# The first loads of a mixture-of-experts layer: x in one transfer, two chunks' weights in one, and a second warm-up product

## The chip, the cores and the metric

The kernel runs on the eight cores of one Trainium2 chip, each with its own eighth of the batches and the same program. The metric is the device time of the slowest core, in microseconds (us), as the median over runs. A profiled execution also has a span, from the first instruction of a core to its last; the span is shorter than the device time by what lies around it.

## The reference, cut to what matters

```python
x = hidden_states                                  # 64 batches x 64 tokens x 256
s0 = relu(x @ swi[0]) @ swo[0]                     # shared expert 0 ("A" in the kernel)
s1 = relu(x @ swi[1]) @ swo[1]                     # shared expert 1 ("B")
eo = relu(x @ wi[label of the batch]) @ wo[label]  # one of 5 experts, chosen by each batch's label
gate_in = concatenate([eo[:, 0], s0[:, 0], s1[:, 0]])     # first token of each batch
w = softmax(relu(gate_in @ g1) @ g2)               # three weights for each batch
return x + eo * w[0] + s0 * w[1] + s1 * w[2]
```

Each wi is 256 x 1024 and each wo 1024 x 256, in float32. A core has 8 batches, so 512 tokens.

## The kernel before

x lies transposed in SBUF: two halves ("c" = 0 and 1) of 128 input features, each 128 partitions x 512 tokens. The hidden layer of 1024 is cut into eight chunks ("f"), and a chunk of A is one bank of 128 x 512.

Most products are made of three cheap ones. A float32 operand is split into an upper part in a shorter format and a lower part that is what is left over; upper x upper, lower x upper and upper x lower are added up (L314). ScalarE (ACT) makes the upper parts (`upper`, L574, and L599 for x), and VectorE (DVE) the lower ones (`lower`, L683, and L775 for x). To have something to do before the first split weights are ready, TensorE (PE) computes the first two chunks of A (`PLAIN = 2`) in plain float32 from the raw operands (L449). There are four such products, c = 0 for both chunks and then c = 1 for both; each is recorded as two matmuls and two weight loads, so eight records. Ahead of them stands one warm-up product of ones with ones (L442), recorded as two matmuls, whose result nobody reads.

Each engine runs its program in the order in which it is written, with waits on semaphores. SyncE (SP) issues the first loads in this order: the half c = 0 of x (256 KB, L224), the weights of chunks 0 and 1 for c = 0 (128 KB, L221), x for c = 1 (256 KB), the weights for c = 1 (128 KB), then three pieces of 256 KB with the rest of the weights wi of A, then wo of A in two halves, then small tables. ACT's queue issues the load of `meta`, the labels and tables from which DVE first works out which expert's weights each job needs (`count_labels` to `name_rows`, fifteen small instructions that end in L734). GpSimd (POOL) then gathers those weights (L261). Only after that chain DVE makes the lower parts of x and of the first piece of weights. The first split product, chunk 2 of A, waits for both.

PE's order after that is written by hand: chunks 2 to 7 of A, A's output products, the experts' units, expert B, the gate, and B's output. DVE and ACT have lists in matching order, at the end of their blocks.

Of the kernel before, what the change touches and what calls it, by code (L numbers as in the profile page):

```python
# [14 lines left out]
P = 128  # L15
CORES = 8
NB, S, D = 64, 64, 256
F, NE, NSH = 1024, 5, 2
B = NB // CORES
TOK = B * S  # L20
DC, FC = D // P, F // P
WCOL = DC * F
K3 = 1 + NSH
H = WCOL // 2
Q = H // 2
# [11 lines left out]
PLAIN = 2  # L37
# [2 lines left out]
GROUP = 32  # L40
GROUPS = P // GROUP
HIDS = 4
WARMUP = 1
FOUR = FC // 2

# [38 lines left out]

WIA_ENDS = (0, PLAIN * P, 2 * PLAIN * P, H, H + Q, WCOL)

def wiA_col(f, c):

    return (c * PLAIN + f) * P if f < PLAIN else (f * DC + c) * P

def build(nc):
    def dram(name, shape, dt=F32, kind="ExternalInput"):
        return nc.dram_tensor(name, shape, dt, kind=kind).ap()

    x_in = dram("x_in", [DC, P, TOK])  # L100
    meta_in = dram("meta_in", [P, B + T_COLS], I32)
    swi_in, swo_in = dram("swi_in", [NSH, P * WCOL]), dram("swo_in", [NSH, P * WCOL])
    wi_in, wo_in = dram("wi_in", [NE * P, WCOL]), dram("wo_in", [NE * P, WCOL])
# [7 lines left out]
    with ctx:  # L111
        def sb(name, shape, dt=F32):
            return ctx.enter_context(nc.sbuf_tensor(name, shape, dt))
# [4 lines left out]
        def sem(name):  # L118
            return ctx.enter_context(nc.semaphore(name))
# [3 lines left out]
        raw_A, raw_B = (raw[0], raw[1]), (raw[3], raw[7])  # L123
# [4 lines left out]
        home = [(w[:, 0, :], w[:, 1, :]) for w in both]  # L128

        x_raw = sb("x_raw", [P, DC, TOK])  # L130
# [33 lines left out]
        out_bank = [bank(f"out_bank{i}") for i in range(DC)]  # L164
        job_bank = [bank(f"job_bank{i}") for i in range(2)]

        x_loaded = [sem(f"x_loaded{c}") for c in range(DC)]
        wiA_loaded, woA_loaded = [sem(f"wiA_loaded{i}") for i in range(5)], [sem(f"woA_loaded{i}") for i in range(2)]
        wB_loaded = [sem("wiB_loaded"), sem("woB_loaded")]
        gathered = [[sem(f"wi{j}_gathered"), sem(f"wo{j}_gathered")] for j in range(JOBS)]  # L170
        meta_loaded, g_loaded, eye_loaded = sem("meta_loaded"), sem("g_loaded"), sem("eye_loaded")
# [17 lines left out]
        block = ctx.enter_context(nc.Block())  # L189

        PIECES = [(raw_A[0], *home[0], a, b) for a, b in zip(WIA_ENDS[2:-1], WIA_ENDS[3:])]
        for src, to in ((raw_A[1], home[1]), (raw_job[0][1], home[0]), (raw_job[1][1], home[1]), (raw_B[0], home[2]), (raw_B[1], home[0])):
            PIECES += [(src, *to, 0, H), (src, *to, H, WCOL)]
        A_WI, (A_WO, DUO1_WO, DUO2_WO, B_WI, B_WO) = 0, range(3, len(PIECES), 2)

        def block_of(w, a, b):

            return w[P * a:P * b].rearrange("(p n) -> p n", p=P)
# [10 lines left out]
        def batch_at(eng, place):  # L210

            return eng.value_load(batch_of[0:1, place:place + 1], min_val=0, max_val=B - 1)

        def by_batch(a, b):
            return a[:, :, :].rearrange("p c (t b) -> p c t b", b=B)[:, :, :, bass.ds(b, 1)].rearrange("p c t o -> p c (t o)")

        @block.sync
        def _(sp):
            def load_wiA(i):
                a, b = WIA_ENDS[i:i + 2]  # L220
                sp.dma_start(raw_A[0][:, a:b], block_of(swi_in[0], a, b)).then_inc(wiA_loaded[i], 16)  # L221

            for c in range(DC):
                sp.dma_start(x_raw[:, c, :], x_in[c]).then_inc(x_loaded[c], 16)  # L224
                load_wiA(c)
            load_wiA(2)
            load_wiA(3)
            load_wiA(4)
            for i in range(2):
                sp.dma_start(raw_A[1][:, i * H:(i + 1) * H], block_of(swo_in[0], i * H, (i + 1) * H)).then_inc(woA_loaded[i], 16)  # L230
            sp.dma_start(eye[:, :], eye_in).then_inc(eye_loaded, 16)
            sp.dma_start(fold[:, :], fold_in).then_inc(g_loaded, 16)

            sp.wait_ge(gathered[1][1], 16)
            sp.wait_ge(hid_full, T1_KEEP + 2)
            sp.dma_start(raw_B[0][:, :], block_of(swi_in[1], 0, WCOL)).then_inc(wB_loaded[0], 16)

            sp.wait_ge(gathered[4][1], 16)
            sp.wait_ge(w_lo_done, DUO1_WO + 2)  # L240
            sp.dma_start(raw_B[1][:, :], block_of(swo_in[1], 0, WCOL)).then_inc(wB_loaded[1], 16)
            sp.dma_start(g1_sb[:, :, :], g1_in.rearrange("p (j n) -> p j n", n=D)).then_inc(g_loaded, 16)
            sp.dma_start(g2_sb[:, :, :], g2_in.rearrange("p (m k) -> p m k", k=K3)).then_inc(g_loaded, 16)

            sp.wait_ge(hid_full, T2_KEEP + 2)
            sp.dma_start(x_tok, xt_in).then_inc(xt_loaded, 16)
            for u in range(4):
                sp.wait_ge(e_written[u], 16)
            sp.dma_start(e_out[:, :, :], e_rows.rearrange("(k p) d -> p k d", p=P)).then_inc(e_loaded, 16)
            for k in (2, 3):  # L250
                sp.wait_ge(out_done, 1 + k)
                sp.dma_start(out[k], acc[:, k, :]).then_inc(stored, 16)
            sp.wait_ge(stored, 16 * 3)

        @block.gpsimd
        def _(pool):
            pool.memset(ones[:, :], 1.0).then_inc(ones_done, 1)

            def gather(j, i):
                w = (wi_in, wo_in)[i]  # L260
                pool.indirect_dma_start(raw_job[j][i][:, :], None, w, bass.IndirectOffsetOnAxis(row_of[:, j:j + 1], 0)  # L261
                                        ).then_inc(gathered[j][i], 16)

            pool.wait_ge(rows_named, 1)
            for i in range(2):
                for j in UNIT_JOBS[TWINS1]:
                    gather(j, i)
            gather(0, 0)
            gather(0, 1)
            gather(1, 0)  # L270

            pool.wait_ge(x_loaded[0], 16)
            pool.wait_ge(x_loaded[1], 16)
            pool.wait_ge(placed, 1)
            for place in (0, 1, 2, 3, 6, 7):
                pool.tensor_copy(xs_raw[:, :, place * S:(place + 1) * S], by_batch(x_raw, batch_at(pool, place))).then_inc(xs_rest_done, 1)

            pool.wait_ge(hid_full, PLAIN)  # L280
            pool.wait_ge(w_lo_done, A_WI + 3)
            gather(1, 1)

            pool.wait_ge(w_lo_done, A_WO + 2)
            gather(4, 0)

            pool.wait_ge(hid_full, T1_KEEP + 2)
            gather(5, 0)

            pool.wait_ge(unit_done, TWINS1 + 1)  # L290
            gather(4, 1)
            gather(5, 1)

            pool.wait_ge(e_rows_named, 1)
            for u in range(4):
                pool.wait_ge(unit_copied, u + 1)
                to = bass.IndirectOffsetOnAxis(row_to[:, UNIT_PLACE[u] // 2:UNIT_PLACE[u] // 2 + 1], 0)
                pool.indirect_dma_start(e_rows, to, unit_out[u % 2][:, :], None).then_inc(e_written[u], 16)  # L299

        @block.tensor
        def _(pe):
# [137 lines left out]
            pe.wait_ge(ones_done, 1)  # L440
            for _ in range(WARMUP):
                pe.matmul(hid[HIDS - 1][:, :], ones[:, :], ones[:, 0:1].to_broadcast([P, 512]), start=True, stop=True)  # L442

            for c in range(DC):
                pe.wait_ge(x_loaded[c], 16)
                pe.wait_ge(wiA_loaded[c], 16)
                for f in range(PLAIN):
                    o = wiA_col(f, c)
                    mm = pe.matmul(hid[f][:, :], raw_A[0][:, o:o + P], x_raw[:, c, :], start=(c == 0), stop=(c == DC - 1),  # L449
                                   skip_group_check=True)  # L450
                    if c == DC - 1:
                        mm.then_inc(hid_full, 1)
# [87 lines left out]
        def _(act):  # L540
# [31 lines left out]
            def upper(k):  # L572
                src, hi, _, a, b = PIECES[k]
                act.activation(hi[:, a:b], src[:, a:b], ACT.Copy).then_inc(w_hi_done, 1)  # L574
# [19 lines left out]
            act.dma_start(meta[:, :], meta_in).then_inc(meta_loaded, 16)  # L594
            act.wait_ge(ones_done, 1)
            act.activation(warm[:, :], ones[:, 0:1], ACT.Exp).then_inc(warmed, 1)
            for c in range(DC):
                act.wait_ge(x_loaded[c], 16)
                act.activation(x_hi[:, c], x_raw[:, c], ACT.Copy).then_inc(x_hi_done, 1)  # L599
            for i in range(3):  # L600
                act.wait_ge(wiA_loaded[2 + i], 16)
                upper(A_WI + i)
            for f in range(4):
                relu_A(f)
# [58 lines left out]
        def _(dve):  # L663
# [16 lines left out]
            def lower(k):  # L680
                src, hi, lo, a, b = PIECES[k]
                dve.wait_ge(w_hi_done, k + 1)
                dve.tensor_tensor(lo[:, a:b], src[:, a:b], hi[:, a:b].bitcast(F32), ALU.subtract).then_inc(w_lo_done, 1)  # L683
# [209 lines left out]
```

## Time and profile before

| | us |
|---|---|
| device time, median of 3 runs | 90.62 (90.59 to 90.84) |
| device time of the profiled execution | 91.64 |
| its span, slowest core (core 2) | 89.5 |
| spans of the eight cores | 87.6 to 89.5 |
| PE busy | 83.2 (93%) |
| DVE, ACT, POOL busy | 42.4, 35.0, 20.7 |
| the four plain products on PE (L449) | 6.4 |

Times in the views count from a core's first instruction. A core's PE is busy nearly the whole span, and the chain of waits, which is followed back from the last instruction, is 91% PE. "PEld" is the weight load of TensorE; a weight load's own length and the distance from one to the next are exact where the end of a matmul is modelled.
### The profile page before, as it was taken

How to read it: one execution, taken by the hardware profiler on the slowest of the kernel's cores; microseconds unless marked ns; L12 is line 12 of the kernel's file. 1: busy time of each engine (PE TensorE's matmuls, PEld its weight loads, DVE VectorE, ACT ScalarE, POOL GpSimd, SP SyncE). 2: the span in 40 equal slices, each digit the busy share in tenths (PEclk: the TensorE clock that was granted, in tenths of full speed). 3: DMA queues.
4: the chain of work that ended last, by engine and by line, in shares of the span. 5: the costliest groups of instructions: out<-in, count | busy, mean ns of one | idle time of the engine just before them, and what ended most of it. 6: DMA issues, size and time to landing. Idle time of an engine off the chain costs nothing.

```text
span 89.5 us, 1290 instructions; the slowest of 8 cores (87.6 to 89.5 us)
## 1 busy us (share of the span) xinstructions
PE 83.2 (93%) x488; PEld 62.4 (70%) x488; DVE 42.4 (47%) x83; ACT 35.0 (39%) x59; POOL 20.7 (23%) x27
## 2 busy tenths in 40 slices
PE   5349999999999999999999999999999999999980
PEld 2024468888852798967989538876688889779970
DVE  0058983889900000667238703476635334015970
ACT  4224656673202240592275236769143240111000
POOL 1000878722874400003720700220120000000000
PEclk9999999999999999999999999999999999999999
DMA  0999999999999999999999988998313300000033
GB/s 13 188 236 320 309 304 319 330 311 330 351 289 362 351 344 333 341 355 337 341 351 304 370 319 187 267 299 288 136 59 114 120 0 0 0 0 7 0 117 117
DMA packets 5462, 20.40 MB, mean 228 GB/s; under 512 B 976, under 2 KB 2384, under 8 KB 3664
## 3 DMA queue, kind: packets, MB, share of 16 engines
q0 software_dynamic: 1920, 13.11, 43.4%
q1 hardware_dynamic: 3120, 6.89, 25.8%
q10 hardware_dynamic: 416, 0.32, 1.6%
q8 instruction: 4, 0.07, 0.3%
q14 instruction: 2, 0.02, 0.1%
HBM read 19.27 MB, written 1.05 MB: 227 GB/s over the span
## 4 chain that ended last, share of the span: by engine, by line
PE 91%; DMA 5%; DVE 1%; issue 0%; SPq 0%
PE hid L314 22%; PE hid L370 8%; PE job_bank L435 8%; PE hid L408 8%; PE hid L449 7%; PE out_bank L354 7%; PE job_bank L354 7%; DMA raw<-swi_in 5%; PE job_bank L386 4%; PE out_bank L333 4%; PE job_bank L333 4%; PE job_bank L388 2%; PE job_bank L335 2%; PE out_bank L335 2%; PE hid L420 2%; PE job_bank L500 1%
## 5 line engine op out<-in xcount | busy, mean ns | idle before, releaser
L314 PE MATMUL hid<-x_hi,home 128*128 128x512 f32 x56 | 19.2, 404 | 0.0
L666 DVE SCALAR_TENSOR_TENSOR h_lo<-hid,h_hi 128x512 fp32r<-128x512 f32 x18 | 12.3, 689 | 10.8 <-ACT h_hi L544 10.8
L683 DVE TENSOR_TENSOR home<-raw,home 128x1024 fp32r<-128x1024 f32 (+1 forms) x13 | 14.0, 1099 | 5.5 <-ACT home L574 5.4
L544 ACT ACTIVATE h_hi<-hid 128x512 fp32r<-128x512 f32 x18 | 10.8, 598 | 13.0 <-PE hid L314 9.8
L574 ACT ACTIVATE home<-raw 128x1024 fp32r<-128x1024 f32 (+1 forms) x13 | 12.1, 954 | 1.8 <-DMA raw<-swi_in 1.8
L314 PEld LDWEIGHTS hid<-x_hi,home 128*128 128x128 f32 x56 | 10.5, 188 | 2.7 <-issue 0.7
L314 PE MATMUL hid<-x_lo,home 128*128 128x512 f32 x28 | 11.0, 392 | 0.0
L261 POOL DMA_INDIRECT raw<-wi_in,row_of x6 | 6.9, 1144 | 10.9 <-DVE row_of L734 7.9
L449 PE MATMUL hid<-x_raw,raw 128*128 128x512 f32 x8 | 6.4, 982 | 2.6 <-DMA raw<-swi_in 2.6
L261 POOL DMA_INDIRECT raw<-wo_in,row_of x6 | 5.7, 944 | 12.6 <-PE job_bank L435 11.1
L299 POOL DMA_INDIRECT e_rows<-unit_out,row_to x4 | 4.7, 1168 | 16.8 <-DVE unit_out L767 10.6
L370 PE MATMUL hid<-xs_raw,raw 128*128 128x128 f32 x64 | 7.7, 276 | 0.0
L370 PEld LDWEIGHTS hid<-xs_raw,raw 128*128 128x128 f32 x64 | 7.4, 192 | 0.5 <-issue 0.4
L449 PEld LDWEIGHTS hid<-x_raw,raw 128*128 128x128 f32 x8 | 2.5, 331 | 7.2 <-DMA x_raw<-x_in 4.1
L435 PE MATMUL job_bank<-raw,h_plain 128*64 128x256 f32 x64 | 7.3, 382 | 0.0
L408 PE MATMUL hid<-raw,xs_raw 128*64 128x512 f32 x32 | 7.3, 598 | 0.0
L354 PE MATMUL out_bank<-home,h_hi 128*128 128x256 f32 x32 | 7.1, 291 | 0.0
L791 DVE TENSOR_TENSOR s_out<-job_bank,s_out 128x256 f32<-128x256 f32 x2 | 0.8, 420 | 12.1 <-ACT s_out L623 12.1
L435 PEld LDWEIGHTS job_bank<-raw,h_plain 128*64 128x64 f32 x64 | 4.4, 137 | 2.5 <-issue 0.4
L333 PE MATMUL out_bank<-home,h_hi 128*128 128x512 f32 x16 | 6.1, 407 | 0.0
L314 PEld LDWEIGHTS hid<-x_lo,home 128*128 128x128 f32 x28 | 5.3, 189 | 1.1 <-issue 0.2
L333 PE MATMUL job_bank<-home,h_hi 128*128 128x512 f32 x16 | 6.0, 397 | 0.0
(100 smaller groups left out, 116.4 us busy)
## 6 DMA issues: line engine op xcount, KB each, us to landing
raw<-swo_in SPq DMA_DIRECT2D x2, 512.0 KB, 8.7
raw<-swi_in SPq DMA_DIRECT2D x1, 1024.0 KB, 11.0
raw<-swo_in SPq DMA_DIRECT2D x1, 1024.0 KB, 7.0
raw<-swi_in SPq DMA_DIRECT2D x3, 256.0 KB, 6.1
g_sb<-g_in SPq DMA_DIRECT2D x1, 768.0 KB, 8.9
x_raw<-x_in SPq DMA_DIRECT2D x2, 256.0 KB, 4.7
xs_raw<-xt_in SPq DMA_DIRECT2D x1, 512.0 KB, 10.5
e_out<-e_rows SPq DMA_DIRECT2D x1, 512.0 KB, 3.7
```

What stands on the lines that cost most here:

```text
L261: pool.indirect_dma_start(raw_job[j][i][:, :], None, w, bass.IndirectOffsetOnAxis(row_of[:, j:j + 1], 0)).then_inc(gathered[j][i], 16)
L314: mm = pe.matmul(hid[q % HIDS][:, 0:n], w[:, o:o + P], x[:, c, x0:x0 + n], start=(c == 0 and i == 0), stop=(c == DC - 1 and i == 2))
L333: pe.matmul(A_to[k][:, :].rearrange("p (i d) -> p i d", d=D), h_hi[:, f, t], both[1][:, :, f * D:(f + 1) * D], start=(f == 0), stop=False, ...
L354: mm = pe.matmul(B_to[k], h[:, f, k * P:(k + 1) * P], w[:, f * D:(f + 1) * D], start=(f == 0 and i == 0), stop=(f == FC - 1 and i == 2))
L370: mm = pe.matmul(hid[q % HIDS][:, g * PT:(g + 1) * PT], raw_job[j][0][:, o:o + P], xs_raw[:, c, x0:x0 + PT], start=(g == 0 and c == 0), st ...
L408: mm = pe.matmul(to[i * S:(i + 1) * S], xs_raw[:, c, x0:x0 + S], w[:, half, c], start=(c == 0), stop=(c == DC - 1), skip_group_check=True)
L435: mm = pe.matmul(unit_bank(u)[i * S:(i + 1) * S, 0:D], h_plain[:, f, i * S:(i + 1) * S], raw_job[j][1][:, f * D:(f + 1) * D], start=(f == ...
L449: mm = pe.matmul(hid[f][:, :], raw_A[0][:, o:o + P], x_raw[:, c, :], start=(c == 0), stop=(c == DC - 1), skip_group_check=True)
L544: act.activation(to, frm, how).then_inc(hid_taken, 1)
L574: act.activation(hi[:, a:b], src[:, a:b], ACT.Copy).then_inc(w_hi_done, 1)
L666: dve.scalar_tensor_tensor(out=to, in0=frm, scalar=0.0, in1=upper_part.bitcast(F32), op0=ALU.max, op1=ALU.subtract).then_inc(h_lo_done, 1)
L683: dve.tensor_tensor(lo[:, a:b], src[:, a:b], hi[:, a:b].bitcast(F32), ALU.subtract).then_inc(w_lo_done, 1)
```

## The change

x is laid out in memory with the partition outermost, so that its two halves come in one transfer of 512 KB. The weights of chunks 0 and 1 for both c come in one transfer of 256 KB. The plain products wait once, for both, ahead of the first of them. ACT's first copy of x waits for all of x. There are two warm-up products instead of one.

```diff
-WARMUP = 1
+WARMUP = 2
-WIA_ENDS = (0, PLAIN * P, 2 * PLAIN * P, H, H + Q, WCOL)
+WIA_ENDS = (0, 2 * PLAIN * P, H, H + Q, WCOL)
-    x_in = dram("x_in", [DC, P, TOK])
+    x_in = dram("x_in", [P, DC, TOK])
...
-            for c in range(DC):
-                sp.dma_start(x_raw[:, c, :], x_in[c]).then_inc(x_loaded[c], 16)
-                load_wiA(c)
-            load_wiA(2)
-            load_wiA(3)
-            load_wiA(4)
+            sp.dma_start(x_raw[:, :, :], x_in).then_inc(x_loaded, 16)
+            for i in range(4):
+                load_wiA(i)
...
-            pool.wait_ge(x_loaded[0], 16)
-            pool.wait_ge(x_loaded[1], 16)
+            pool.wait_ge(x_loaded, 16)
...
+            pe.wait_ge(x_loaded, 16)
+            pe.wait_ge(wiA_loaded[0], 16)
             for c in range(DC):
-                pe.wait_ge(x_loaded[c], 16)
-                pe.wait_ge(wiA_loaded[c], 16)
                 for f in range(PLAIN):
...
+            act.wait_ge(x_loaded, 16)
             for c in range(DC):
-                act.wait_ge(x_loaded[c], 16)
                 act.activation(x_hi[:, c], x_raw[:, c], ACT.Copy).then_inc(x_hi_done, 1)
             for i in range(3):
-                act.wait_ge(wiA_loaded[2 + i], 16)
+                act.wait_ge(wiA_loaded[1 + i], 16)
                 upper(A_WI + i)
```

SP's queue at the start of the program, before the change (`raw<-swi_in` is the weights wi of A; the width is in float32 per partition):

```order
L224 DMA x_raw<-x_in 128x512
L221 DMA raw<-swi_in 128x256
L224 DMA x_raw<-x_in 128x512
L221 DMA raw<-swi_in 128x256
L221 DMA raw<-swi_in 128x512 x3
L230 DMA raw<-swo_in 128x1024 x2
```

The same place after it:

```order
L223 DMA x_raw<-x_in 128x1024
L221 DMA raw<-swi_in 128x512 x4
L227 DMA raw<-swo_in 128x1024 x2
```

Four issues have become two, and everything behind them stands two issues earlier; the bytes ahead of each later piece are the same.

PE at the start of the program after the change (before, the plain products of c = 1 had a wait of their own and there was one product on `ones`):

```order
L438 MATMUL hid<-ones 128x512 [waits ones_done]
L438 MATMUL hid<-ones 128x512
L445 MATMUL hid<-x_raw,raw 128x512 [waits wiA_loaded0,x_loaded]
L445 MATMUL hid<-x_raw,raw 128x512 x3
L310 MATMUL hid<-x_hi,home 128x512 [waits w_lo_done,x_lo_done]
```

The first plain product now stands behind all 768 KB and not behind the first 384 KB, and a second warm-up product stands ahead of it.

## Rows read from the trace of the kernel before

**Rows 1.** Cores, three of eight: span and mean granted clock

```profile
core 1: 88.5 us, clock 1.000
core 2: 89.5 us, clock 1.000
core 6: 87.6 us, clock 1.000
```

**Rows 2.** Chain of waits, core 2: shares by engine, then start, length, what

```profile
PE 91%; DMA 5%; DVE 1%; issue 0%; SPq 0%
...
1.18 4.33 DMA raw<-swi_in
...
5.65 6.45 PE hid L449 x8
```

**Rows 3.** PE's waits, core 2: who waited for whom, total, times, longest

```profile
PE hid L449 <- DMA raw<-swi_in: 2.6, 1, 2.6
PE hid L442 <- POOL ones L257: 1.0, 1, 1.0
```

**Rows 4.** Timeline of PE: start, length, what; cores 2 (two rows), 1, 4, 6

```profile
1.00 2.08 PE L442 MATMUL hid<-ones 128*128 128x512 f32 x2 [1.00 <-POOL ones L257]
5.65 6.45 PE L449 MATMUL hid<-x_raw,raw 128*128 128x512 f32 x8 [2.57 <-DMA raw<-swi_in]
...
4.35 6.60 PE L449 MATMUL hid<-x_raw,raw 128*128 128x512 f32 x8 [1.28 <-DMA raw<-swi_in]
...
5.41 5.09 PE L449 MATMUL hid<-x_raw,raw 128*128 128x512 f32 x8 [2.33 <-DMA raw<-swi_in]
...
4.77 5.28 PE L449 MATMUL hid<-x_raw,raw 128*128 128x512 f32 x8 [1.70 <-DMA raw<-swi_in]
```

**Rows 5.** Timeline of PE's weight loads in the plain products; core 2, then core 6

```profile
10.05 0.34 PEld L449 LDWEIGHTS hid<-x_raw,raw 128*128 128x128 f32 x1 [0.52 <-issue]
10.90 0.34 PEld L449 LDWEIGHTS hid<-x_raw,raw 128*128 128x128 f32 x1 [0.52 <-issue]
...
8.17 0.19 PEld L449 LDWEIGHTS hid<-x_raw,raw 128*128 128x128 f32 x1 [0.37 <-issue]
8.60 0.19 PEld L449 LDWEIGHTS hid<-x_raw,raw 128*128 128x128 f32 x1 [0.24 <-issue]
```

**Rows 6.** Timeline of SP's queue, core 2

```profile
0.75 0.38 SPq L224 DMA_DIRECT2D x_raw<-x_in  x1
1.18 0.42 SPq L221 DMA_DIRECT2D raw<-swi_in  x1
1.65 0.42 SPq L224 DMA_DIRECT2D x_raw<-x_in  x1
2.12 1.85 SPq L221 DMA_DIRECT2D raw<-swi_in  x4
```

**Rows 7.** Timeline of ACT's first copies; core 2 (three rows), then cores 4, 6

```profile
5.16 0.63 ACT L599 ACTIVATE x_hi<-x_raw 128x512 fp32r<-128x512 f32 x1 [2.45 <-DMA x_raw<-x_in]
6.69 0.63 ACT L599 ACTIVATE x_hi<-x_raw 128x512 fp32r<-128x512 f32 x1 [0.90 <-DMA x_raw<-x_in]
8.51 1.27 ACT L574 ACTIVATE home<-raw 128x512 fp32r<-128x512 f32 x2 [1.19 <-DMA raw<-swi_in]
...
7.17 0.63 ACT L599 ACTIVATE x_hi<-x_raw 128x512 fp32r<-128x512 f32 x1 [1.71 <-DMA x_raw<-x_in]
...
5.81 0.63 ACT L599 ACTIVATE x_hi<-x_raw 128x512 fp32r<-128x512 f32 x1 [1.01 <-DMA x_raw<-x_in]
```

**Rows 8.** Timeline of DVE ahead of the split products; core 2, then core 1

```profile
5.34 0.17 DVE L708 TENSOR_SCALAR lab<-meta 128x8 f32<-128x8 int32 x1 [5.34 <-DMA meta<-meta_in]
...
8.49 1.29 DVE L775 TENSOR_TENSOR x_lo<-x_raw,x_hi 128x512 fp32r<-128x512 f32 x2
9.70 2.06 DVE L683 TENSOR_TENSOR home<-raw,home 128x512 fp32r<-128x512 f32 x3
...
10.06 2.10 DVE L683 TENSOR_TENSOR home<-raw,home 128x512 fp32r<-128x512 f32 x3 [1.59 <-ACT home L574]
```

More of the change, by code:

```diff
@@ L165, in build @@
         job_bank = [bank(f"job_bank{i}") for i in range(2)]
-        x_loaded = [sem(f"x_loaded{c}") for c in range(DC)]
-        wiA_loaded, woA_loaded = [sem(f"wiA_loaded{i}") for i in range(5)], [sem(f"woA_loaded{i}") for i in range(2)]
+        x_loaded = sem("x_loaded")
+        wiA_loaded, woA_loaded = [sem(f"wiA_loaded{i}") for i in range(4)], [sem(f"woA_loaded{i}") for i in range(2)]
         wB_loaded = [sem("wiB_loaded"), sem("woB_loaded")]
@@ L189, in build @@
         block = ctx.enter_context(nc.Block())
-        PIECES = [(raw_A[0], *home[0], a, b) for a, b in zip(WIA_ENDS[2:-1], WIA_ENDS[3:])]
+        PIECES = [(raw_A[0], *home[0], a, b) for a, b in zip(WIA_ENDS[1:-1], WIA_ENDS[2:])]
         for src, to in ((raw_A[1], home[1]), (raw_job[0][1], home[0]), (raw_job[1][1], home[1]), (raw_B[0], home[2]), (raw_B[1], home[0])):
@@ L866 @@
     swi = laid_in(L0_cond_swi)
-    n = WIA_ENDS[2]
+    n = WIA_ENDS[1]
     early = swi[0, :, 0:n].reshape(P, PLAIN, DC, P).transpose(0, 2, 1, 3).reshape(P, n)
@@ L881 @@
         mine = x[c * B:(c + 1) * B]
-        by_outputs = mine.reshape(B, S, DC, P).transpose(2, 3, 1, 0).reshape(DC, P, TOK)
+        by_outputs = mine.reshape(B, S, DC, P).transpose(3, 2, 1, 0).reshape(P, DC, TOK)
         by_tokens = mine.transpose(1, 0, 2).reshape(BLOCKS, P, D).transpose(1, 0, 2)
```

## The prediction

> **What bounds the kernel now.** I read the shares of the chain of waits first. PE is 91% of it [rows 2], and PE's own list of waits has only two entries, one for `ones` at the start and one of 2.6 us for the first weights [rows 3]. So on core 2, the slowest, PE never waits for another engine after its plain products have begun: whatever delays or hastens the end of those products moves the end of the kernel by the same amount.
>
> The cores confirm it. The eight records of the plain products end at 5.65 + 6.45 = 12.10 us on core 2, at 4.35 + 6.60 = 10.95 on core 1 and at 4.77 + 5.28 = 10.05 on core 6 [rows 4]; the spans are 89.5, 88.5 and 87.6 [rows 1]. The rest is 77.4, 77.55 and 77.55 us. The cores differ by what happens in the first 12 us, and the slowest core gives the time. So the question is: when do the plain products end on the unluckiest of eight cores?
>
> Two things set that: when the first product starts, and at which of its two clock levels TensorE runs. The granted clock does not tell the levels apart; the weight loads do. On core 2 they follow each other by 10.90 - 10.05 = 0.85 us and take 0.34 us, which is the 1.2 GHz level; on core 6 by 8.60 - 8.17 = 0.43 us and take 0.19 us, which is the 2.4 GHz level [rows 5]. Core 2 is still slow at 10.90, 5.25 us after its start; core 6 is fast at 8.17, 3.4 us after its start. After one warm-up product (1.00 to 3.08 us, rows 4) every core is thus back at or still at the slow level when the data come, and rises at a moment that differs from core to core. Eight records would take 8 x 0.85 + 0.4 = 7.2 us all slow (0.4 is what the record of the warm-up product, 2.08 us, has beyond 2 x 0.85) and 8 x 0.43 + 0.2 = 3.6 us all fast. Where no data are missing in between they now take 5.09 us (core 4) to 6.45 us (core 2).
>
> **The change part by part.**
>
> *The start of the first product.* It now needs 384 KB and starts at 4.35 to 5.65 us on the cores shown. It will need all 768 KB. Today the second half of x has landed at 5.81 us on core 6, 6.69 on core 2 and 7.17 on core 4 [rows 7]; 6.5 is the middle. The weights behind it have no row, since PE had them by the time it asked. The nearest row is the first pair: x for c = 0 at 5.16 and its weights at 5.65 on core 2, so 0.5 us [rows 7, 4]. That gives 7.0 us with today's transfers.
>
> Against it stands a saving. SP needs 1.65 - 1.18 = 0.47 us per issue [rows 6]; the last of the 768 KB is issued at 2.12 now and at 1.18 then, 0.94 us earlier. The rows of a transfer also double (4 KB and 2 KB per partition instead of 2 KB and 1 KB). If the transfers wait for issue, up to 0.94 us comes back; if the DMA engines or memory are the limit, nothing does, or a little is even lost because one late engine now holds up everything. I take the half, 0.5 us, and a first start at 6.5 us. The ends: no earlier than today's start of the slowest core, 5.6 us; no later than today's landing of the piece behind, 8.5 us [rows 7].
>
> *The second warm-up product.* Two more records at 0.85 us: the warm-up runs from 1.00 to about 1.00 + 4 x 0.85 + 0.4 = 4.8 us instead of 3.08. The first product starts at 6.5, so it costs nothing itself; its cover is PE's wait for the loads, and it would cost up to 0.4 us only where these land before 4.8. Its worth is what it does to the clock: between nothing (the eight records take up to 7.2 us) and everything (they take 3.6 us). For the time, the unluckiest of eight cores counts. The one warm-up product left no core fast. Core 2 had worked without a gap from 5.65 to 10.90, and core 6 only from 4.77 to 8.17, so the same work takes effect at moments up to 2 us apart. Two products will therefore raise the clock on some cores before the data come, and not on others; between the end of the warm-up and the first product there are then some 1.7 to 2 us of idle PE. I take it that at least one of the eight is not helped. For this core the eight records take between 5.09 and 7.2 us; as the slowest of the unhelped ones it is nearer to core 2's 6.45, and I take 6.3.
>
> The Trainium skill (TensorE: Matmul & The Clock Gate, Part 1, "What's actually happening") says that the array's clock is throttled by default and that activity releases it, and that the monitor behind it does not start afresh with a kernel, so the moment of the rise varies. Cores 2 and 6, which rise after 5.25 and 3.4 us of the same work, agree. By that page warming is a matter of luck per core, which is why I do not credit the second product to the slowest one.
>
> *ACT, DVE, POOL.* ACT's first copy of x waits for all of x, so it begins at some 6.0 to 6.7 us instead of 5.16. Both copies take 0.63 us and are done by 8.0. Behind them in ACT's queue are the weight pieces, first needed at 8.51, and DVE asks for the copies at 8.49, when its label chain is through [rows 7, 8]: nothing is late. Were x to land after 7.2, the copies would hold up DVE by the excess. DVE's first piece of lower weights is done at 9.70 + 0.69 = 10.4 us on core 2 and at 10.06 + 0.7 = 10.8 on core 1, both before PE asks on the unlucky core. That piece may land up to 0.94 us earlier, which is worth nothing while PE is later. POOL's wait for x stands behind its first gathers and behind a wait for the table of places that DVE makes long after; I cost it at nothing.
>
> *Sum.* On the slowest core: 6.5 + 6.3 = 12.8 us against 12.10, so +0.7 us. The span goes from 89.5 to 90.2 and the profiled execution's own 91.64 to 92.3. That execution was 1.0 us above the median of the runs, 90.62; the difference applied to the median gives 91.3 us.
>
> **The rivals.**
>
> *A: the clock is up on all cores.* If 3.8 us of warm-up instead of 2.1 suffice everywhere, and the level holds over the gap, the products end at 6.5 + 3.6 = 10.1 us. Then another wait decides, DVE's first lower weights at 10.4 (core 2) and 10.8 (core 1) [rows 8], which PE sees as a wait of 0.3 to 0.7 us. The slowest core is then core 1 as today, 88.5, so -1.0 us: 89.6 us. For it: nearly double the warm-up. Against it: cores 1 and 2 needed over 5 us of plain work.
>
> *B: start and clock cancel.* Loads in fewer pieces start the products at 5.9 us, and with 6.2 us of records they end at 12.1, as now: 90.6 us.
>
> *C: an unlucky core stays slow throughout.* The other side of my case at its worst, one mechanism: the pause of about 2 us between warm-up and data leaves the clock low, and the rise comes only after all eight records. 6.6 + 7.2 = 13.8 us, +1.7: 92.3 us. It decides from a start at about 6.3 us on, since 5.25 us after the start core 2 was still slow. For it: core 2 ran nearly seven of eight records slow with an earlier start.
>
> *D: the larger transfers pay.* The rows do not show what a 4 KB row costs beside a 2 KB one. If the full 0.94 us of earlier issue and a bit of faster transfer come back, the first product starts at 5.6 and lucky clocks on more cores give 6.0 us: 11.6, -0.5: 90.1 us. The Trainium skill (DMA: Bandwidth & Descriptors, "Rules for kernel authors") tells authors to coalesce small transfers into large ones and to aim at 1 MiB or more in one; by that rule this change is a gain in the loads. No row here shows a transfer of x in one piece.
>
> **How the numbers follow.** My forecast 0.40, C 0.15, B 0.18, A 0.15, D 0.12. A change under 0.3% (0.27 us) can't be told from none here. Slower is the forecast and C, 0.55; the same is B, 0.18; faster is A and D, 0.27. The predicted time is the forecast's, 91.3 us. The range goes from just above A's end to C's, 89.7 to 92.3; the forecast alone, with a start at 6.2 to 6.8 and records of 6.1 to 6.5 us, gives 90.8 to 91.8.
>
> **What would show it.** Start of the first plain product: 6.2 to 6.8 us on most cores, at least 1 us later than now. The second warm-up ends near 4.8 and nobody waits for it. Weight loads of the plain products: 0.19 us from the first on some cores, 0.34 at first on others; the slowest core is one of the latter, and its plain products end at 12.5 to 13.2. From there to the end 77.5 us as now. I am wrong if all cores are fast from the first record (A), if the first start is below 5.8 us (D), or if the slowest core is one that waits for DVE's lower weights.

## The result: 4% slower, and the profile after

| | before | after |
|---|---|---|
| device time, median of 7 runs | 90.7 us (90.41 to 91.33) | 94.82 us (94.31 to 96.33) |
| ratio | | 1.0425, 95% interval 1.0391 to 1.046 |
| spans of the cores, first profile | 87.6 to 89.5 | 88.7 to 94.2 |
| spans of the cores, second profile | | 87.7 to 92.0 |

The change costs 4 us. The direction is the one forecast; the size is far outside the range, which ended at 92.3.

The first profile of the changed kernel is of an execution of 96.33 us, the slowest of its seven. A second profile was therefore taken, of an execution of 94.11 us, and most of what follows is read from that one. Some executions of any of these kernels are clearly slower than the rest; the ratio above, and the times and ratios below, are of the others. First the cores of that second profile (span and mean granted clock):

```profile
core 0: 90.7 us, clock 0.981
core 1: 88.6 us, clock 1.000
core 2: 88.2 us, clock 1.000
core 3: 91.5 us, clock 0.981
core 4: 91.8 us, clock 0.999
core 5: 89.1 us, clock 0.996
core 6: 92.0 us, clock 1.000
core 7: 87.7 us, clock 1.000
```

Four cores end at 87.7 to 89.1 us, within the 87.6 to 89.5 of all eight before; four end at 90.7 to 92.0. The timeline of PE (start, length, what) shows the same two groups in the plain products; cores 6, 4, 3, then 1 and 7:

```profile
8.46 6.14 PE L445 MATMUL hid<-x_raw,raw 128*128 128x512 f32 x8 [3.67 <-DMA raw<-swi_in]
...
8.38 6.00 PE L445 MATMUL hid<-x_raw,raw 128*128 128x512 f32 x8 [3.60 <-DMA raw<-swi_in]
...
8.88 5.22 PE L445 MATMUL hid<-x_raw,raw 128*128 128x512 f32 x8 [4.10 <-DMA raw<-swi_in]
...
6.10 3.67 PE L445 MATMUL hid<-x_raw,raw 128*128 128x512 f32 x8 [1.36 <-DMA raw<-swi_in]
...
5.99 3.67 PE L445 MATMUL hid<-x_raw,raw 128*128 128x512 f32 x8 [1.21 <-DMA raw<-swi_in]
```

These answer to [rows 4], where the starts were 4.35 to 5.65 us. Cores 1 and 7 get their data at about 6 us and run all eight records fast, in 3.67 us. Cores 3, 4 and 6 get them at 8.4 to 8.9 and run mostly slow, in 5.22 to 6.14 us. On core 6 the products end at 8.46 + 6.14 = 14.60 us, and 92.0 - 14.60 = 77.4 us follow, the same rest as before the change (77.4 on core 2). So the whole loss is in the first 15 us, as in the prediction's picture; nothing was lost later.

The mean clock of 0.981 on cores 0 and 3 has a reason. Before the change the granted clock read 1.00 at either level of TensorE. Here it does not always. Busy time of the engines in the stretch from 9 to 12 us, in the second profile, core 0 and then core 6 (the number before the last two is the granted clock):

```profile
9.00:12.00 3.00, 3.00 (x5) 1.31 (x4) 2.79 (x10) 1.84 (x3) 1.22 (x1) 0.50 0.93 327
9.00:12.00 3.00, 3.00 (x4) 1.00 (x3) 2.81 (x9) 1.89 (x3) 1.29 (x1) 1.00 0.96 291
```

Both cores run slow in this stretch. Core 6 had been slow since its start, and there the granted clock reads 1.00. On core 0 the first records after the pause had been fast, and the clock then fell while it worked: the granted clock reads 0.50. On core 3 it fell at about 8.6 us, just before the data came. So a clock that is low from the start does not show in this row, and one that has risen and fallen again does.

In the first profile one core was later still. Its chain of waits (start, length, what) and PE's own waits, core 1:

```profile
1.18 8.83 DMA raw<-swi_in
10.15 6.60 PE hid L445 x8
...
PE hid L445 <- DMA raw<-swi_in: 5.4, 1, 5.4
```

The weights' transfer, issued at 1.18 us, released PE only at about 10 us. Before it was 4.33 us in the same place [rows 2]. All of x was there at 6.63 us on this core (ACT's first copy), so here it was the piece behind x that came late.

### The profile page after: what moved, and what is told of

Its sections match the earlier page's. It is cut to its first block, busy times and chain, and to the rows that moved or that the text cites. A ratio compares the mean times of both kernels' runs of the same rounds, so it can differ in the third digit from the quotient of the medians.

```text
span 94.2 us, 1291 instructions; the slowest of 8 cores (88.7 to 94.2 us)
## 1 busy us (share of the span) xinstructions
PE 85.0 (90%) x490; PEld 63.2 (67%) x490; DVE 42.2 (45%) x83; ACT 34.8 (37%) x59; POOL 20.2 (21%) x27
## 4 chain that ended last, share of the span: by engine, by line
PE 86%; DMA 9%; DVE 1%; issue 0%; SPq 0%
PE hid L310 21%; DMA raw<-swi_in 9%; PE hid L366 8%; PE job_bank L431 8%; PE hid L404 8%; PE hid L445 7%; PE out_bank L350 7%; PE job_bank L350 6%; PE job_bank L382 4%; PE out_bank L329 4%; PE job_bank L329 4%; PE job_bank L331 2%; PE job_bank L384 2%; PE out_bank L331 2%; PE hid L416 2%; PE job_bank L496 1%
## 5 line engine op out<-in xcount | busy, mean ns | idle before, releaser
L258 POOL DMA_INDIRECT raw<-wi_in,row_of x6 | 6.4, 1070 | 13.1 <-DVE row_of L730 10.2
L258 POOL DMA_INDIRECT raw<-wo_in,row_of x6 | 5.7, 942 | 12.5 <-PE job_bank L431 11.1
L350 PE MATMUL job_bank<-home,h_hi 128*128 128x256 f32 x32 | 6.0, 285 | 0.0
```

Of the source, the lines that this page charges most:

```text
L350: mm = pe.matmul(B_to[k], h[:, f, k * P:(k + 1) * P], w[:, f * D:(f + 1) * D], start=(f == 0 and i == 0), stop=(f == FC - 1 and i == 2))
```

## The experiments

Twelve runs were made: nine new kernels, one of them three times, and the changed kernel again. All comparisons are with the kernel before on the same chip.

**Which part costs?** Four kernels, each with one part of the change or without one.

The first adds only the warm-up product:

```diff
-WARMUP = 1
+WARMUP = 2
```

> Only the second warm-up product is added; loads and waits as before. Theory L (the loss comes from the loads: the first product waits for 768 KB that land late): this costs nothing, 90.2 to 91.0 us, since the second product ends near 4.8 us and the first pair of loads lands at 4.3 to 5.7; if anything 0.3 us faster. Theory W (the second warm-up hurts, by the clock or by holding PE when data come): most of the +4 us is here, 93 us or more.

Measured: 90.25 and 90.53 us, too few for a ratio, beside 90.56 to 91.25 for the kernel before. Theory W falls for the kernel before: the second warm-up alone costs nothing where the data come early. The spans are 87.4 to 88.4 on all cores. Whether it is a gain is taken up below.

The second leaves the loads in four pieces and one warm-up, but PE waits for all four first:

```diff
             for c in range(DC):
                 pe.wait_ge(x_loaded[c], 16)
                 pe.wait_ge(wiA_loaded[c], 16)
+            for c in range(DC):
                 for f in range(PLAIN):
```

> One warm-up product, the loads in the four pieces of before, but PE waits for all four ahead of the first plain product. Theory L-wait (the wait for all 768 KB is what costs, whatever the pieces): the slowest core starts at 7 to 10 us, 93 to 95 us. Theory L-size (the four pieces land in good time, only the large transfers land late): the start is at 6.3 to 7.5 us, 91.2 to 92.5 us.

Measured: 93.5 us (93.4 to 94.73), ratio 1.028 (1.0219 to 1.0341). That is in the range of theory L-wait. It is the largest part of the loss, 2.6 us, with no transfer changed. PE's rows on core 3, the slowest, and on core 0:

```profile
9.38 5.71 PE L450 MATMUL hid<-x_raw,raw 128*128 128x512 f32 x8 [6.31 <-DMA raw<-swi_in]
...
7.26 6.32 PE L450 MATMUL hid<-x_raw,raw 128*128 128x512 f32 x8 [4.18 <-DMA raw<-swi_in]
```

Seven cores start at 6.86 to 7.87 us and one at 9.38. That is also when the last of the four small transfers lands, on all eight cores. The wait that replaced two waits costs because half of the work used to be done by then: on core 2 of before four of the eight records, 4 x 0.85 us, ran from 5.65 to 9.1 us while the second half came in.

The third is the changed kernel with `WARMUP = 1`:

> The changed kernel with one warm-up product. Theory L: 94 to 95.5 us, as the changed kernel or up to 0.7 us slower, since fewer cores have a fast clock when the data come. Theory W: back near 91 us.

Measured: 94.0 us (93.77 to 94.2), ratio 1.0323 (1.023 to 1.0415), beside 1.0335 for the changed kernel on another chip, further down. As theory L had it, taking the second warm-up out gives nothing back that can be told.

The fourth has only x in one transfer:

```diff
-            for c in range(DC):
-                sp.dma_start(x_raw[:, c, :], x_in[c]).then_inc(x_loaded[c], 16)
-                load_wiA(c)
+            sp.dma_start(x_raw[:, :, :], x_in).then_inc(x_loaded, 16)
+            load_wiA(0)
+            load_wiA(1)
...
+            pe.wait_ge(x_loaded, 16)
             for c in range(DC):
-                pe.wait_ge(x_loaded[c], 16)
                 pe.wait_ge(wiA_loaded[c], 16)
```

> Only x comes in one transfer (512 KB, laid out by partition), then the weights in two of 128 KB; PE waits for x once and for each of the weight pieces; one warm-up product. Theory L-size: a large x is what lands late, 93 us or more. Theory L-wait: the start needs x and the first 128 KB of weights, 640 of 768 KB, so most of the loss, 92.5 to 94.5 us. If it is the weights in one piece: below 91.5 us.

Measured: 93.25 us (93.12 to 93.44), ratio 1.0245 (1.0158 to 1.0332). The first product now needs 640 KB instead of 384, and starts anywhere between 4.94 and 7.43 us. So x in one transfer, with the wait for all of it, gives most of the loss. The expectations of both theories overlapped here, so this run alone does not part them.

**Does the size of a transfer count beside the wait?** The changed kernel again, and the changed kernel with x cut in two, in the same layout and with the same single wait for all of it:

```diff
-            sp.dma_start(x_raw[:, :, :], x_in).then_inc(x_loaded, 16)
+            for c in range(DC):
+                sp.dma_start(x_raw[:, c, :], x_in[:, c, :]).then_inc(x_loaded, 16)
```

> The changed kernel once more, for a second profile beside the others of this group: 94 to 95.5 us. If the lateness of the first product comes from two cores that share a memory stack, one served ahead of the other, then in each pair (0,1), (2,3), (4,5), (6,7) one core has x near 5 us and the other near 6.5 to 7; if it is chance per core, early and late ones fall anywhere.

> The changed kernel with x in two transfers of 256 KB instead of one of 512 KB, everything else kept (layout by partition, one wait for all of x, weights in one, two warm-up products). If the size of the transfer is what makes the late core late: near the run in which PE waits for all four small ones, 93.0 to 93.8 us. If only the wait for all 768 KB counts: 94 to 95.5 us, as the changed kernel.

Measured: 94.14 us (94.11 to 94.73), ratio 1.0335 (1.0263 to 1.0407), for the changed kernel; 93.45 us (93.31 to 93.54), ratio 1.0243 (1.0184 to 1.0301), with x cut. The four times of the one and the three of the other do not overlap, though the two intervals do: the large x costs some 0.7 us on top of the wait. The cut halves the transfer and also its rows (4 KB to 2 KB per partition), so it does not say which of the two counts. The large pieces of the third kernel (94.0) against the small ones of the second (93.5), both with one warm-up, give 0.5 us, but there the single times overlap.

What the size does is in ACT's rows, whose first copy starts when all of x is there. The second profile of the changed kernel, cores 0 to 7 in order:

```profile
7.09 1.15 ACT L595 ACTIVATE x_hi<-x_raw 128x512 fp32r<-128x512 f32 x2 [4.41 <-DMA x_raw<-x_in]
...
5.18 1.15 ACT L595 ACTIVATE x_hi<-x_raw 128x512 fp32r<-128x512 f32 x2 [2.48 <-DMA x_raw<-x_in]
...
5.26 1.15 ACT L595 ACTIVATE x_hi<-x_raw 128x512 fp32r<-128x512 f32 x2 [2.58 <-DMA x_raw<-x_in]
...
7.05 1.15 ACT L595 ACTIVATE x_hi<-x_raw 128x512 fp32r<-128x512 f32 x2 [4.35 <-DMA x_raw<-x_in]
...
7.58 1.15 ACT L595 ACTIVATE x_hi<-x_raw 128x512 fp32r<-128x512 f32 x2 [4.90 <-DMA x_raw<-x_in]
...
4.94 1.15 ACT L595 ACTIVATE x_hi<-x_raw 128x512 fp32r<-128x512 f32 x2 [2.24 <-DMA x_raw<-x_in]
...
6.64 1.15 ACT L595 ACTIVATE x_hi<-x_raw 128x512 fp32r<-128x512 f32 x2 [3.94 <-DMA x_raw<-x_in]
...
4.68 1.15 ACT L595 ACTIVATE x_hi<-x_raw 128x512 fp32r<-128x512 f32 x2 [1.98 <-DMA x_raw<-x_in]
```

Take them by twos, cores (0, 1), (2, 3), (4, 5), (6, 7): in each pair one core has x at 4.7 to 5.3 us and the other at 6.6 to 7.6. Which of the two is early changes from run to run, but in all five profiles with x in one transfer issued first (two of the changed kernel, those with one and with four warm-ups, and that with x alone in one) each of the four pairs has one core before 5.8 and one after 5.9, most of them 1.3 us or more apart. The pattern needs x to be the first load: in the run further down where the small load of the labels is issued ahead of it, x comes at 6.3 to 7.4 us on all eight cores, and the cores of a pair are 0.4 to 1.0 us apart. In [rows 7] the second half of x, with small transfers, came between 5.8 and 7.2, and with x cut in two the two cores of a pair are 0.2, 0.2, 1.1 and 1.5 us apart. The early core has all of x sooner than before the change. The late one pays for it, and the time is that of the late one.

The Trainium skill (HBM Reference, Specifications) says that two cores share one memory stack and its bandwidth. The pairs in these rows fit that. That one core of a pair is served ahead of the other when its transfer is large is a reading of the rows; no run here had one core of a pair idle, which would be the test.

**The weights in one transfer.** The order x for c = 0, weights of both, x for c = 1, with one warm-up and the waits per half kept:

```diff
-WIA_ENDS = (0, PLAIN * P, 2 * PLAIN * P, H, H + Q, WCOL)
+WIA_ENDS = (0, 2 * PLAIN * P, H, H + Q, WCOL)
...
-                load_wiA(c)
+                if c == 0:
+                    load_wiA(0)
...
-                pe.wait_ge(wiA_loaded[c], 16)
+                pe.wait_ge(wiA_loaded[0], 16)
```

> Only the weights of the first two chunks come in one transfer (x for c = 0, then the 256 KB of weights, then x for c = 1), one warm-up product, the waits per half kept. The first product needs 512 KB instead of 384, the third one all 768. If the start on the slowest core goes by the bytes ahead of it: start at 5.5 to 7 us, 91.0 to 92.5 us. If only transfers of 512 KB are late: no slower than 91.2.

Measured: 91.45 us (90.94 to 92.07), ratio 1.0054 (1.0016 to 1.0093). The starts are 4.57 to 5.74 us: 128 KB more ahead of the first product cost little, 0.5 us in all. The slowest core (core 4) starts at 5.74 us; its start and the time are both in the range of the first theory, near the lower end. The time is above the second theory's 91.2, but by less than the spread of the single times.

**What is the clock worth?** The changed kernel with `WARMUP = 4`, so that PE is busy until the data come:

> The changed kernel with four warm-up products instead of two, so that PE works until 6 to 8 us. If the low clock at a late start is half of the loss: the first plain products run at 0.43 us a record on every core, 3.6 us instead of 5.4 to 6.6, and the slowest core gains 2 to 3 us: 91.5 to 92.8 us. If the clock plays no part, because DVE's weights are waited for instead: 94 us or more. The start of a core whose data land at 6.2 may be held up by up to 1.5 us.

Measured: 92.96 us (92.2 to 93.53), ratio 1.0205 (1.0135 to 1.0275), so 1.2 us less than the changed kernel on the same chip. The clock is up for all eight records on every core, 3.6 us of plain products instead of up to 6.1. PE's rows on core 2:

```profile
8.23 3.67 PE L445 MATMUL hid<-x_raw,raw 128*128 128x512 f32 x8 [0.74 <-DMA raw<-swi_in]
12.22 0.47 PE L310 MATMUL hid<-x_hi,home 128*128 128x512 f32 x1 [0.32 <-DVE home L679]
```

The products end at 11.9, and now the next wait shows, of 0.3 us, for DVE's lower weights. Seven of the eight cores wait for DVE there, for 0.2 to 0.6 us. The gain is smaller than the 2 to 3 us expected, and 92.96 is just outside the range of either theory; this wait takes back a part of it, and late starts of up to 8.3 us stay. DVE's chain starts with the labels:

```profile
7.05 0.17 DVE L704 TENSOR_SCALAR lab<-meta 128x8 f32<-128x8 int32 x1 [7.05 <-DMA meta<-meta_in]
```

Before the change the labels were there at 5.34 us on core 2 [rows 8]. In both kernels they come 0.2 to 0.3 us behind the first transfer of x on this core (5.16 and 6.78 us), although they are on another queue. So the same kernel was run with the labels' load issued first by SP:

```diff
-            act.dma_start(meta[:, :], meta_in).then_inc(meta_loaded, 16)
+            sp.dma_start(meta[:, :], meta_in).then_inc(meta_loaded, 16)
             sp.dma_start(x_raw[:, :, :], x_in).then_inc(x_loaded, 16)
```

> The changed kernel with four warm-up products and the labels' load issued first, by SP ahead of x, instead of by ACT. If the label chain on DVE, which starts when this load lands (5.4 to 7.1 us with four warm-ups), holds up the first split product: it lands at 3 to 4.5 us and the split product starts at 10.5 to 11.5 us instead of 10.5 to 12.2: 91.8 to 92.4 us. If it does not: 92.9 us as with four warm-ups alone.

Measured: 91.36 and 91.53 us, too few for an interval, on another chip than the run with four warm-ups alone; both are below the forecast's 91.8 to 92.4. The labels land at 2.5 to 3.4 us and no core waits for DVE any more; the split product starts at 10.4 to 11.3. But the starts of the plain products also draw together, 7.3 to 8.2 us on the eight cores instead of 6.5 to 8.3, so the slowest core gained in two ways and this run does not part them. Why the starts drew together is open.

**Is a better warm-up a gain for the kernel before?** Its first products were slow too [rows 5]. Two and three warm-up products, loads and waits as before:

> The kernel before with only the second warm-up product, timed in more rounds: its profile had spans of 87.4 to 88.4 us. If the clock theory holds for the kernel before too: 90.0 to 90.5 us, 0.3 to 0.7 us faster than the kernel before. If it was chance: no difference.

> The kernel before with two warm-up products, once more for an interval against the kernel before on one chip: 0.3 to 0.7 us faster if the profile's spans (87.4 to 88.4) stand for more than one execution, no difference if not.

> The kernel before with three warm-up products. They end at 5.3 to 6.1 us, later than the first loads land (4.2 to 5.7), but the clock is then up on every core: the plain products end at 9.0 to 9.8 us and the first split product starts when DVE's lower weights are there, as with two: 90.0 to 90.6 us. If the late start counts: 0.3 to 0.5 us more than with two.

Measured: the first of these gave a single usable time, 90.69 us, and no verdict. Repeated, two warm-ups gave 90.47 us (90.14 to 91.37), ratio 0.9978 (0.9944 to 1.0011): at best 0.2%, not told from none. Three warm-ups gave 90.41 us (90.06 to 91.16), ratio 0.9947 (0.9914 to 0.998): faster than the kernel before by 0.5%, and not told from two warm-ups. The profile with three is of an execution of 94.33 us, outside that range: on core 5 the second half of the data came only at 11.17 us and its span was 92.2, while the other seven cores took 87.5 to 88.3. PE on core 0 with two warm-ups, then core 2 with three:

```profile
1.00 3.65 PE L442 MATMUL hid<-ones 128*128 128x512 f32 x4 [1.00 <-POOL ones L257]
4.54 1.96 PE L449 MATMUL hid<-x_raw,raw 128*128 128x512 f32 x4
7.05 1.96 PE L449 MATMUL hid<-x_raw,raw 128*128 128x512 f32 x4 [0.56 <-DMA raw<-swi_in]
10.02 0.47 PE L314 MATMUL hid<-x_hi,home 128*128 128x512 f32 x1 [1.01 <-DVE home L683]
...
1.00 5.49 PE L442 MATMUL hid<-ones 128*128 128x512 f32 x6 [1.00 <-POOL ones L257]
6.28 3.81 PE L449 MATMUL hid<-x_raw,raw 128*128 128x512 f32 x8
10.41 0.47 PE L314 MATMUL hid<-x_hi,home 128*128 128x512 f32 x1 [0.32 <-DVE home L683]
```

The plain products end at 9.0 and 10.1 us, and the split product waits for DVE at 10.0 and 10.4. With two warm-ups all eight cores wait there, for 0.2 to 1.0 us. So the first products are no longer what bounds the start: a part of what they gain is lost in this wait. With three it had been expected that the clock is up on every core from the first record; it was not: on cores 0, 2, 4 and 6 the first plain records still ran slow.

## Why the prediction missed the size

**What bounds.** Right. The rest after the plain products is 77.4 us before and after, and the slowest core gives the time.

**Start of the first product.** This is the step that failed. It said 6.5 us; the late cores started at 7.93 to 8.88 us, in the first profile one at 10.15. Four parts of that term were wrong.

The largest on the slowest core is the wait for the weights behind x, which was put at 0.5 us. On core 6 x was there at 6.64 us, close to the 6.5 assumed, and the weights at 8.46, so 1.8 us. Over the eight cores of the second profile it is 0.8 to 1.8 us, and on core 1 of the first 3.5 us. The prediction said that no row of before shows it for the second half. That holds for core 2; on core 1 PE had to wait for these weights. ACT's second copy and PE's fifth weight load, core 1 of before:

```profile
7.02 0.63 ACT L599 ACTIVATE x_hi<-x_raw 128x512 fp32r<-128x512 f32 x1 [2.55 <-DMA x_raw<-x_in]
7.93 0.50 PEld L449 LDWEIGHTS hid<-x_raw,raw 128*128 128x128 f32 x2 [1.40 <-DMA x_raw<-x_in]
```

That is 0.9 us between the two.

The saving of 0.5 us for fewer issues and longer rows is not there: issued earlier, the last of the 768 KB did not land earlier on the cores that count: 6.9 to 7.9 us on seven cores with small transfers (and 9.4 on one), 5.9 to 9.0 with large ones (and 10.1 on core 1 of the first profile). I took the middle of the cores for x (6.5), where the argument itself said that the unluckiest counts; the late cores had it at 6.64 to 7.58. And I let the larger transfer gain, or lose "a little"; it spreads the cores of a pair apart. On core 6 the miss of 1.96 us is 1.32 for the weights, 0.5 for the saving and 0.14 for x.

**Length of the eight records.** Right in size: 6.3 us forecast on the slowest core, 6.14 and 6.00 measured on the two slowest of the second profile, 6.60 in the first.

**The second warm-up.** Right that PE's wait covers it and that it is of no help to the slowest core; without it the changed kernel takes as long, as far as can be told. It did help lucky cores, four of which (over two profiles) ran in 3.67 us. What it does to the others was foreseen only in part. The prediction had cores whose clock rises before the data and cores whose clock does not. There is a third kind, whose clock rises and falls again, as on cores 0 and 3 above. Their pauses between warm-up and data were 3.2 and 4.1 us, where 1.7 to 2 us had been expected. At least one core with a mean granted clock of 0.96 to 0.98 stands in ten of the eleven executions of the changed kernel and in all three with x cut, and in five of the eleven it is the slowest core that has the lowest, 0.963. With one or with four warm-up products no core of the changed kernel has it. No trace was kept of a core with 0.963, so what that costs is open.

**ACT, DVE, POOL.** ACT's one wait cost nothing by itself. Not foreseen was that the load of the labels would be held up beside x, to 4.9 to 7.8 us in the second profile instead of 3.9 to 5.3. On the late cores it is hidden behind the even later plain products. On cores 1, 2 and 7, where these were fast, PE waits for DVE for 0.4 to 0.9 us.

**The sum.** It set 12.8 us against 12.10 for the end of the plain products. Measured is 14.60, 1.8 us more, of which the start is 8.46 - 6.5 = 1.96 and the length -0.16. A second error is in the last line. The profiled execution before, 91.64, was 1 us above the median because core 2 was unlucky in just this stage: its products ended at 12.10 against 10.0 to 11.1 on the others. I then carried the difference over to the median as if the median run had such a core 2 as well. From an ordinary 11.1 the same 12.8 would have been +1.7 us. The two errors, 1.8 and 1.0, make the 2.8 us between 91.3 and the 94.1 of the profiled execution.

**The rivals.** C was nearest in time, with 92.3 us. Its eight records all slow, 7.2 us, were not seen: the longest in the two profiles are 6.60. Its start of 6.6 us was as early as the forecast's, so its time was too low as well. A fell at once (a clock that is up on every core needed four warm-ups). D had the effect of the large transfers with the wrong sign for the slowest core; the rule of the Trainium skill to coalesce (DMA: Bandwidth & Descriptors, "Rules for kernel authors") agrees here with the early core of each pair only, which has its 512 KB by 4.4 to 5.7 us. B needed a start at 5.9.

Put together from the runs: the wait for everything +2.6 us, the large transfers +0.5 to 0.7, the second warm-up nothing that can be told: 3.1 to 3.3 us, beside 3.1 us from the ratio of 1.0335. The terms come from runs on two chips, so that they add up this well is in part luck. The first measurement had 1.0425; the two intervals only just meet, and what makes the 0.8 us between them is open.

## What to carry to other kernels

Let the first work start on the first small piece of data, and keep a wait per piece: merging two waits can cost nearly the work that used to run between them, here 2.6 us where 3.4 us of work (4 x 0.85) ran before the second half. In a program on eight cores ask of every load when it lands on the worst core, not on the middle one; a change that quickens half of the cores and slows the others is a loss. When a piece stands behind another, look for the gap between the two on every core, not on one. When a median is forecast from one profiled execution, find out first whether that execution was unlucky in the very stage that the change touches.

## What the runs showed of the hardware

A transfer of 512 KB started by all cores at 0.75 us lands early on one core of every pair of neighbouring cores and late on the other, 4.4 to 5.7 and 6.0 to 7.6 us over five profiles; in one of the twenty pairs the two are only 0.4 us apart. With a load of 60 KB ahead of it, in one profile, the two times become one, 6.3 to 7.4 us. A small load on another queue (60 KB, the labels) lands late where x does: 7.05 us with x at 6.8 on core 2 of the kernel with four warm-ups, beside 5.34 in the kernel before.

TensorE can be at the fast level when work begins after a pause and fall back while it works. Weight loads on core 5 of the first profile, after a pause from 4.55 to 6.69 us, and the stretch from 8 to 11 us of the same core:

```profile
7.20 0.19 PEld L445 LDWEIGHTS hid<-x_raw,raw 128*128 128x128 f32 x1 [0.24 <-issue]
7.64 0.34 PEld L445 LDWEIGHTS hid<-x_raw,raw 128*128 128x128 f32 x1 [0.26 <-issue]
...
10.20 0.34 PEld L445 LDWEIGHTS hid<-x_raw,raw 128*128 128x128 f32 x1 [0.52 <-issue]
11.04 0.19 PEld L445 LDWEIGHTS hid<-x_raw,raw 128*128 128x128 f32 x1 [0.50 <-issue]
...
8.00:11.00 3.00, 3.00 (x4) 1.01 (x3) 2.96 (x7) 1.26 (x2) 2.08 (x2) 0.50 0.91 303
```

The loads take 0.19 us (the 2.4 GHz level), then 0.34 us from 7.64 on (1.2 GHz) though PE never paused again, and 0.19 once more at 11.04. The granted clock is 0.50 in the slow stretch. In the two profiles of the changed kernel and the one with x cut, five cores that were fast after a pause of 1.2 to 1.8 us stayed fast, and six that were fast after one of 1.9 to 3.2 us fell back. The pause does not decide alone: with four products a core stayed fast after 2.0 us, and with two in the kernel before one did after 2.1 us (core 7, between its two halves). So a warm-up that ends long before the data is worth little, and the one of four products, which left pauses of 0 to 2.0 us, kept all eight cores fast.
